# Wide attention: the products with the four weight matrices in two column halves of TensorE

## Time and profile before

| quantity | value |
|---|---|
| time, median of 3 runs | 2356.72 us (2353.28 to 2361.72) |
| span of the profiled execution | 2348.3 us |
| TensorE matmul, busy | 2052.1 us (87%), 20735 instructions |
| TensorE weight load, busy | 1381.5 us (59%), 20735 instructions |
| VectorE busy | 1544.7 us (66%) |
| ScalarE busy | 1199.0 us (51%) |
| GpSimd busy | 825.0 us (35%) |

### The profile page before, as it was taken

How to read it: one execution, slowest core, us unless ns; L and a number is a source line. 1 busy time by engine, 2 the same in 40 slices (tenths; PEclk the granted TensorE clock), 3 DMA queues, 4 the chain that set the end, 5 groups by cost and what they waited for, 6 DMA issues and landing times. The chain is left out here.

```text
span 2348.3 us, 52692 instructions
## 1 busy us (share of the span) xinstructions
PE 2052.1 (87%) x20735; PEld 1381.5 (59%) x20735; DVE 1544.7 (66%) x2742; ACT 1199.0 (51%) x2044; POOL 825.0 (35%) x1272
## 2 busy tenths in 40 slices
PE   6999999999959997998689989997599985479996
PEld 3666666666648995555578966664345543335553
DVE  5777777777743435666354447774688875768884
ACT  3444444444343324665623326655477776447774
POOL 4444444444423432332144414441233322433330
PEclk9999999999969998999789989998699997769998
DMA  5000000000000022444000214441244420134441
GB/s 167 1 1 1 1 1 1 1 1 1 1 6 2 14 46 70 113 113 99 2 4 1 55 29 113 113 112 32 70 100 115 113 61 1 42 80 107 113 109 46
DMA packets 142787, 120.97 MB, mean 52 GB/s; under 512 B 11808, under 2 KB 127408, under 8 KB 142548
## 3 DMA queue, kind: packets, MB, share of 16 engines
q1 hardware_dynamic: 142548, 117.64, 21.1%
HBM read 63.48 MB, written 54.12 MB: 50 GB/s over the span
## 5 line engine op out<-in xcount | busy, mean ns | idle before, releaser
L906 DVE TENSOR_REDUCE l_group_mx<-maxima 128x4 f32<-128x1024 f32 x248 | 304.0, 1226 | 69.0 <-PE maxima L699 67.5
L834 ACT ACTIVATE l_group_pr<-scores 128x1024 f32<-128x1024 f32 x256 | 261.5, 1021 | 71.7 <-PE scores L720 69.1
L2171 POOL TENSOR_TENSOR l_wide_tiles_sum<-l_wide_pr 128x256 f32<-128x256 f32 x256 | 180.7, 727 | 212.4 <-ACT l_wide_pr L2114 212.4
L2142 DVE RECIPROCAL l_wide_rc<-bank 128x256 f32<-128x256 f32 x128 | 223.8, 1749 | 8.4 <-PE bank L2075 7.9
L2114 ACT ACTIVATE l_wide_pr<-scores 128x512 f32<-128x512 f32 x256 | 139.1, 595 | 163.1 <-PE scores L2058 163.1
L2126 DVE TENSOR_REDUCE l_wide_mx<-maxima 128x2 f32<-128x512 f32 x248 | 159.4, 685 | 52.6 <-PE maxima L2038 52.0
L906 DVE TENSOR_REDUCE l_slope_mx<-maxima 128x6 f32<-128x768 f32 x124 | 118.9, 959 | 74.2 <-PE maxima L706 72.7
L2104 ACT ACTIVATE l_wide_qk<-bank 128x512 f32<-128x512 f32 x128 | 76.4, 597 | 175.2 <-PE bank L2025 175.2
L906 DVE TENSOR_REDUCE l_rope_mx<-maxima 128x6 f32<-128x768 f32 x124 | 118.8, 958 | 56.3 <-PE maxima L706 55.4
L834 ACT ACTIVATE l_slope_pr<-scores 128x768 f32<-128x768 f32 x128 | 103.5, 809 | 87.0 <-PE scores L727 86.8
L834 ACT ACTIVATE l_rope_pr<-scores 128x768 f32<-128x768 f32 x128 | 103.7, 811 | 77.0 <-PE scores L727 76.8
(11 more groups left out here) (468 smaller groups left out, 4853.5 us busy)
## 6 DMA issues: line engine op xcount, KB each, us to landing
l_group_st<-stack_dram SPq DMA_DIRECT2D x64, 384.0 KB, 5.5
l_slope_st<-stack_dram SPq DMA_DIRECT2D x32, 384.0 KB, 5.6
l_rope_st<-stack_dram SPq DMA_DIRECT2D x32, 384.0 KB, 5.5
stack_dram<-l_group_parts SPq DMA_DIRECT2D x64, 192.0 KB, 2.3
stack_dram<-l_group_parts SPq DMA_DIRECT2D x64, 128.0 KB, 1.9
stack_dram<-l_slope_parts SPq DMA_DIRECT2D x32, 192.0 KB, 2.4
stack_dram<-l_rope_parts SPq DMA_DIRECT2D x32, 192.0 KB, 2.3
stack_dram<-l_slope_parts SPq DMA_DIRECT2D x32, 128.0 KB, 2.3
```

Source lines behind the costliest of these rows:

```text
L834: act.activation(pr[:, i % AHEAD, :, 0:keys], Tp[:, :, 0:keys], ACT.Exp).then_inc(s["exps"], 1)
L906: dve.tensor_reduce(mx[:, b % 2, :, :, i], max_bank(i, b)[:, :, 0:BLOCKS * keys].rearrange("p z (a k) -> p z a k", k=keys), AX.X, ALU.max, ...
L2142: own.done(dve.reciprocal(rc[:], Ob[i % 2][:, S:2 * S]))
L2171: pool.tensor_tensor(tiles_sum[:, i % 2, z, :], pr[:, i % 2, z, 0:S], pr[:, i % 2, z, S:2 * S], ALU.add).then_inc(s["added"], 1)
```

```diff
                     for z, w in enumerate((W["wq"], W["wk"])):
-                        ins = pe.matmul(bank[:, z * S:(z + 1) * S], w[:, i * P:(i + 1) * P], xnt[:, at, :],
-                                        start=True, stop=True)
+                        for half in range(2):
+                            ins = pe.matmul(bank[rows(half), z * S:(z + 1) * S], w[:, i * P + half * D64:i * P + (half + 1) * D64],
+                                            xnt[:, at, :], start=True, stop=True)
                     ins.then_inc(full[m], 1)
                 elif what == "v":
...
-                    pe.matmul(bank[:], xnt[:, at, (i // 2) * P:(i // 2 + 1) * P],
-                              W["wv"][:, (i % 2) * 512:(i % 2 + 1) * 512], start=True, stop=True).then_inc(full[m], 1)
+                    for half in range(2):
+                        first = (i // 2) * P + half * D64
+                        ins = pe.matmul(bank[rows(half), :], xnt[:, at, first:first + D64],
+                                        W["wv"][:, (i % 2) * 512:(i % 2 + 1) * 512], start=True, stop=True)
+                    ins.then_inc(full[m], 1)
...
-                        ins = pe.matmul(bank[:, 0:C], att_t[:, at, c, i * P:(i + 1) * P], W["wo"][:, c, :],
-                                        start=(c == 0), stop=(c == PAIRS - 1))
+                        for half in range(2):
+                            first = i * P + half * D64
+                            ins = pe.matmul(bank[rows(half), 0:C], att_t[:, at, c, first:first + D64], W["wo"][:, c, :],
+                                            start=(c == 0), stop=(c == PAIRS - 1))
                     ins.then_inc(full[m], 1)
```

## The result

The kernel takes 2337.73 us (median of 6 runs, 2335.67 to 2344.17) where the kernel before takes 2355.02 in the runs beside them: a ratio of 0.9931, 95% interval 0.9913 to 0.9948, about 16 us faster. This lies outside the predicted range of 2344 to 2375 us. The profiled execution's span is 2340.3 us; against 2348.3 that is only 8.0, because the later layers, whose code is the same, took longer in that execution: the last matmul of the wide layer's output product began at 653.9 us before and at 636.3 after, 17.6 sooner, and what follows took 1694.4 and 1704.0 us. What the change does is therefore read inside the wide layer, where the granted clock was 1.00 in the traces of both kernels and of the three experiments (97 to 590 us).

A forecast was written before the change was run, and what follows sets the result against it. TensorE was taken to bound the wide layer. A likely gain of 5 us over 16 batches and a loss of 6 us over 32 output tiles summed to +1 us: 2358 us, range 2344 to 2375.

The forecast's parts named there:

- TensorE bounds the layer: Wide layer: TensorE busy 318.19 of 320 us, so every change in the distance between its groups goes straight into the end.
- the passage from the sum to Q: Seven slots of a batch: going from halves to the whole array is taken away, gaining 0.7 us a batch, up to 1.3.
- the last half running alone: Sum ahead of Q: its 0.085 us excess over the steady rate, expected to happen ahead of the scores instead.
- a half product is dearer in steady work: Q, K and V: about 0.025 us more for each Q or K, 0.05 for each quarter of V.
- The 0.6 us a batch booked as loss: Q, K and V in halves: 16 x 0.025 + 4 x 0.05 = 0.6 us a batch lost in steady work.
- the output tile, with 32 instructions for 16: Output product: 0.2 us more a tile, allowed 0.05 to 0.3; over 32 tiles 2 to 10 us, likely 6.
- loads as long as the products: Output tile before the change: 1.88 us for 16 instructions, 0.118 each, its weight loads taking as long as its products.
- the risk that it could be paced no faster than the values' 0.114 us: Output tile: 32 half instructions would take 3.65 us, the kernel 57 us more, 2413 us; slower in all had chance 0.33.
- the likely forecast: Q, K, V and the passage together: a gain of 0.1 to 0.7 us a batch, likely 0.3, so 5 us over 16.
- the forecast of 1 us more: Whole kernel: batch gain of 5 us against output tile loss of 6, no change that can be told, 2358 us.

## Why the prediction was wrong

The forecast was no change, 2358 us, and the kernel became 16 us faster (ratio 0.9931, interval 0.9913 to 0.9948).

The main cause: in the wide attention TensorE loses about 0.2 us each time it goes from products in column halves to products on the whole array. Seven of the eight slots of a batch had such a passage, from the sum (the sums of the probabilities, in halves) to Q. The change removes it from six of them; in the seventh, which holds a transpose on the whole array, it moves behind V. Before, the sum took 0.54 us and the Q behind it 0.53; with Q, K, V and the output product in halves both take 0.43, and what follows is no dearer. This is shown by taking the parts alone. With only Q and K in halves the passage moved behind K in the slots with V or an output tile, the way from the sum to the scores in a slot with V was 2.45 us for 2.46 before, and the kernel was 3 us faster (0.9977 to 0.9997). With only V and the output product in halves the passage stayed, a second came behind K, that way was 2.60 us, and the kernel was 11 us slower (1.0031 to 1.0064). Together the two parts are 16 us faster. A product is not quicker for being split; it is the unbroken run of one shape from the values to the output tile that pays.

- That TensorE bounds the layer, so that every change in the distance of its groups reaches the end, held: a batch became 1.13 us shorter, 38.41 to 37.29 us.
- The prediction saw the passage from the sum to Q, 0.085 us in the sum and 0.10 in Q over its steady rates. It held that the sum's part, "the last half running alone", would only move to ahead of the scores. This step failed. The sum fell to 0.43 us, 0.11 less, and nothing came back ahead of the scores: the last product there takes 0.53 us on the whole array (K before, the first pair of lines) and 0.54 in halves (K after, the second). Leaving for the scores' shape costs the same from either.

```profile
316.92 0.59 PE L2025 MATMUL bank<-l_wide_xnt,w_k 128*128 128x256 f32 x2
317.45 0.39 PE L2054 MATMUL scores<-l_wide_shift,pick 64*128 64x512 bf16 x2
```

```profile
308.82 0.60 PE L2026 MATMUL bank<-l_wide_xnt,w_k 128*64 128x256 f32 x4
309.36 0.39 PE L2058 MATMUL scores<-l_wide_shift,pick 64*128 64x512 bf16 x2
```

- That a half product is dearer in steady work, 0.455 us for 0.43, failed too. The 0.455 came from the values, whose 0.91 us holds a passage of its own, out of the maxima's halves of rows. Where the values follow K in halves they take 0.87, 0.435 a product, and the sum, Q and K all take 0.43. The 0.6 us a batch booked as loss was nothing.
- That the output tile, with 32 instructions for 16, would take 0.05 to 0.3 us more failed: it takes 1.85 us for 1.88. Its loads were busy for 52.4 us and its products for 52.7 before (100 to 620 us), which is the prediction's "loads as long as the products", though the rows it names show no loads. An instruction with 64 columns of weights and 128 columns that move is paced at 1.85 / 32 = 0.058 us, so the risk that it could be paced no faster than the values' 0.114 us did not come about.
- Not foreseen: part of the gain is given back. In the last slot of a batch VectorE, not TensorE, sets the turn: its division and maxima stand ahead of the copy of the next batch's shift. TensorE's wait for that copy went from 0.24 to 0.51 us a batch. With the division of that slot moved behind the copy the wait was gone and the kernel took 0.9895 of the time before (0.9880 to 0.9911), by the ratios about 8 us less than with the change alone.

The account of a batch, by the distances from the sum to the next scores in the two traces (outside the last slot they are the same to 0.01 us from batch to batch): a slot with nothing behind K gains 0.19 us (1.59 to 1.40), three with V 0.21 each (2.46 to 2.25), the one with V and a transpose 0.09 (2.72 to 2.63, as there the passage into the whole array now stands behind V), two with an output tile 0.24 each (3.38 to 3.14); the last slot, from the transpose of the maxima to the scores, loses 0.24 by its wait (2.87 to 3.11). 0.19 + 0.63 + 0.09 + 0.48 - 0.24 = 1.15 us, against a measured 1.13 a batch and 18 us for 16.

By terms: the passages gave 1.33 us a batch (1.15 without the loss of 0.24 and without the 0.03 of each tile), where the likely forecast had about 0.9 (its 0.3 and the 0.6 that it took off for dearer halves), 7 us more over 16 batches. The dearer halves cost nothing, 10 us less; a tile gained 0.03 us where it was to lose 0.19, 7 us less over 32 tiles; the wait took 4 us back. This turns the forecast of 1 us more into about 19 less, where the trace has 18.

The Trainium skill, in "TensorEngine Tiling (Array Packing)", section "Tiling Modes", says that a change of the tiling mode, and not just of the tile, drains TensorE. The traces fit this: 0.54 us for the sum ahead of the whole array, 0.43 ahead of halves. In "TensorE: Matmul & The Clock Gate", section "Step-by-step: what each phase is for", it says that a load can be pulled ahead of matmuls in flight when the row groups do not conflict or the load goes to the background weight buffer. Here that held within one shape, with Q's load 0.21 us ahead of its matmul, and at the passage it did not: the load and its matmul began 0.01 us apart, behind 0.39 us in which the loader idled. The draining itself is in no row, and how the 0.2 us divide between it and a load in the open was not separated by a run.

## What to carry to other kernels

Count the places where TensorE changes the shape in which its array is used, and give neighbouring products one shape, even by splitting a full-width product into two column halves; here each passage avoided gave 0.2 us, and splitting only some of the neighbours gave 3 us of the 16 or lost 11. Take a steady rate from a group whose neighbours on both sides have the same shape, since a passage shows in the group ahead of it and in the one behind (the values 0.92 us for 0.87, K ahead of the scores 0.53 for 0.43). When the engine that bounds a stage gets faster, look next at the turn of the outer loop, where an engine with slack on average may be the one waited for (VectorE was busy for 241.59 of 320 us of the layer before).

## What the hardware showed that was not expected

Two column halves of an f32 product, with twice as many loads and matmuls, ran at the pace of the whole array to within the reading: 0.43 us for a product with 256 columns, and 1.85 us for 1.88 for an output tile, 0.058 us an instruction. The loads did not slow it: one of 64 columns took 137 ns for 192 ns with 128, though there were two for one.
